# Between two attentions: the feed-forward bias product moved ahead of a transpose, value products cut into smaller pieces, key corrections moved behind the statistics

## What was changed

At the last output of the first attention, TensorE does two tiles of the first value product ahead of the spreading (it was four), and two more tiles and one tile of the second product behind it (it was four); the three tiles left over come after the output. In the list, the bias product stands ahead of the turn under a kind of its own, "b"; half of the value product of pair 2, part 1 follows the turn ("w"), its other half comes before the last key chunk; the feed-forward product comes before key chunk 1, which no longer waits for the addition itself. VectorE takes the low half of key chunk 1 behind the second statistics, and that of chunk 2 behind the normalisation.

```diff
--- before.py
+++ after.py
@@ -309,8 +309,8 @@
         FIRST_Q = [7, 5, 2]
 
 
-        CHAIN = [("v", i) for i in range(2, 9)] + [("k", 0), ("t", 0), ("k", 1), ("f", 0), ("k", 2), ("k", 3),
-                 ("v", 9)]
+        CHAIN = [("v", i) for i in range(2, 9)] + [("k", 0), ("b", 0), ("t", 0), ("w", 0), ("f", 0), ("k", 1), ("k", 2),
+                 ("v", 9), ("k", 3)]
 
 
         AMONG = [("k", 2, 0), ("k", 2, 1), ("k", 2, 2), ("q", 1, 0), ("q", 1, 1)] + [("v", 2, t) for t in range(*VTILES[2])] + [
@@ -1092,8 +1092,7 @@
             normalise(1)
             dve.wait_ge(y_ready, 2 * NT)
             quantise(Y, Z[:, 0], Z[:, 1], NT, xd_ready)
-            for c in range(2):
-                keys1_low(1, c)
+            keys1_low(1, 0)
             for i in range(NT):
                 dve.wait_ge(ff_done, i + 1)
                 nc.vector.scalar_tensor_tensor(out=X[:, i, :], in0=FFBANK[i][:, 0:E], scalar=GATE[:, 2:3], in1=X[:, i, :],
@@ -1101,9 +1100,10 @@
                 dve.wait_ge(ff_added, i + 1)
                 row_stats(2, i)
             variance(2)
-            keys1_low(1, 2)
+            keys1_low(1, 1)
             dve.wait_ge(yt_done, 2)
             normalise(2)
+            keys1_low(1, 2)
             keys1_low(1, 3)
             keys1_low(2, 0)
             queries1_low(0)
@@ -1505,9 +1505,10 @@
                     pe.wait_ge(fwt_evac, 1)
                     pe.wait_ge(kv_hi, 2 * NCH)
                     pe.wait_ge(kv_lo, 2 * NCH)
-                    values1(0, 0)
+                    values1(0, 0, (0, 1))
                     spread(0, L.iters - 1)
-                    values1(0, 1)
+                    values1(0, 0, (2, 3))
+                    values1(0, 1, (4,))
                     output(0, L.iters - 1)
                 else:
                     output_by_head()
@@ -1554,6 +1555,8 @@
                     pe.wait_ge(osb_done[0], L0.iters)
                     pe.wait_ge(xd_ready, 1)
                     turn(Y, BANK[5]).then_inc(yt_done, 1)
+                elif kind == "b":
+
                     pe.wait_ge(x_added[0], L0.iters + NT - 1)
                     pe.wait_ge(ffb_loaded, 16)
                     for t in range(NT):
@@ -1564,15 +1567,19 @@
                         for k in range(KC):
                             last = mm(FFBANK[t][:, 0:E], YT[:, k, P * t:P * t + P], FWT[:, k, :], start=False, stop=k == KC - 1)
                         last.then_inc(ff_done, 1)
+                elif kind == "w":
+                    pe.wait_ge(kv_vout, 9)
+                    values1(2, 1, (4, 5))
+                elif kind == "v" and i == 9:
+                    values1(2, 1, (6, 7))
                 elif kind == "v":
+                    if i == 2:
+                        values1(0, 1, (5, 6, 7))
                     if i >= 3:
 
-                        pe.wait_ge(kv_vout, 9 if i == 9 else i - 2)
+                        pe.wait_ge(kv_vout, i - 2)
                     values1(*divmod(i, NCH))
                 else:
-                    if i == 1:
-
-                        pe.wait_ge(x_added[0], L0.iters + NT - 1)
                     if i >= 2:
 
                         pe.wait_ge(kv_lo, 2 * (NCH + i - 1))
```

## The computation

```python
x = x + tanh(g_xattn[0]) * L0_xattn(layernorm(x), ctx)      # 16 heads of 16, position bias, 1601 keys
x = x + tanh(g_ffn[0]) * (mx_quantize(layernorm(x)) @ mx_quantize(weight).T + bias)   # 256 -> 256, blocks of 32
x = x + tanh(g_xattn[1]) * L1_xattn(layernorm(x), ctx, ctx) # 16 heads of 64, 1601 keys
x = x + tanh(g_ffn[1]) * L1_moe(layernorm(x))               # 8 experts, the top 2 count
```

## The kernel as it stood

| | |
|---|---|
| median of 3 executions | 406.58 us (405.42 to 407.05) |
| the profiled execution's own time | 408.46 us |
| its span, slowest core (4) | 406.6 us |
| spans of cores 0 to 7 | 400.7, 402.3, 402.5, 402.1, 406.6, 402.8, 400.6, 402.7 us |
| mean granted clock of cores 0 to 7 | 0.996, 0.992, 0.992, 0.991, 0.987, 0.991, 0.996, 0.992 |
| busy share, core 4: PE, DVE, ACT, POOL | 94%, 73%, 62%, 41% |
| chain that ended last | PE 71%, DVE 15%, ACT 5%, issue 4%, DMA 4% |

### Its profile

How to read it: one execution, slowest core, us unless ns; L and a number is a source line. 1 busy time by engine, 2 the same in 40 slices (tenths; PEclk the granted TensorE clock), 3 DMA queues, 4 the chain that set the end, 5 groups by cost and what they waited for, 6 DMA issues and landing times.

```text
span 406.6 us, 13809 instructions; the slowest of 8 cores (400.6 to 406.6 us)
## 1 busy us (share of the span) xinstructions
PE 382.5 (94%) x5970; PEld 289.5 (71%) x5970; DVE 298.3 (73%) x572; ACT 253.7 (62%) x477; POOL 165.7 (41%) x162
## 2 busy tenths in 40 slices
PE   5979899999989999879999999999999999999996
PEld 5549554555444586556888898888989867788886
DVE  4859786899926486887978878788786868767443
ACT  2663588778598544867767857678576758334442
POOL 2250130049970400329775654766546586000000
PEclk9889999999999998999999999999999999999999
DMA  7957133223000100410211113111131150000000
GB/s 172 200 109 162 54 105 106 81 65 96 4 2 3 42 2 3 143 43 2 105 42 55 54 44 105 42 63 46 42 107 42 27 183 3 2 0 2 2 2 26
DMA packets 14701, 24.25 MB, mean 60 GB/s; under 512 B 1275, under 2 KB 9852, under 8 KB 14628
## 3 DMA queue, kind: packets, MB, share of 16 engines
q1 hardware_dynamic: 14225, 23.09, 20.4%
q10 hardware_dynamic: 416, 0.28, 0.5%
HBM read 17.37 MB, written 0.26 MB: 43 GB/s over the span
## 4 chain that ended last, share of the span: by engine, by line
PE 71%; DVE 15%; ACT 5%; issue 4%; DMA 4%; SPq 0%; POOL 0%; ACTq 0%; DVEq 0%; POOLq 0%
PE bank L1184 54%; PE bank L1403 13%; DVE MX L898 9%; ACT PB L658 3%; DMA U<-ctx_t 2%; DMA U<-W1H 2%; PE bank L1190 1%; PE bank L1431 1%; DVE U L984 1%; DVE WQ L984 1%; PE bank L1208 1%; PE bank L1565 1%; ACT ACC L551 1%; ACT R L592 0%; DVE X L944 0%
## 5 line engine op out<-in xcount | busy, mean ns | idle before, releaser
L898 DVE TENSOR_REDUCE MX<-bank 128x1 f32<-128x400 f32 (+1 forms) x256 | 133.4, 567 | 45.2 <-PE bank L1184 44.2
L658 ACT ACTIVATE PB<-bank 128x512 f32<-128x512 f32 (+1 forms) x208 | 120.7, 595 | 41.0 <-PE bank L1184 38.3
L530 POOL TENSOR_TENSOR ACC<-ACC,PB 128x512 f32<-128x512 f32 (+1 forms) x77 | 106.4, 1382 | 59.5 <-DVE ACC L969 32.0
L1184 PE MATMUL bank<-U 109*32 109x512 f16 (+2 forms) x920 | 71.3, 359 | 8.0 <-ACT PB L658 2.7
L1184 PEld LDWEIGHTS bank<-U 109*32 109x32 f16 x920 | 26.4, 96 | 35.8 <-ACT PB L658 16.0
L1403 PE MATMUL bank<-PB,U 128*32 128x256 f32 (+2 forms) x520 | 49.3, 379 | 0.2 <-ACT PB L658 0.2
L1403 PE MATMUL bank<-PB,R 128*64 128x256 f32 (+1 forms) x312 | 41.7, 380 | 0.0
L1184 PE MATMUL bank<-QA,R 128*64 128x256 f16 x312 | 39.7, 273 | 0.8 <-ACT PB L658 0.5
L1184 PE MATMUL bank<-QB,R 128*64 128x256 f16 x312 | 39.7, 272 | 0.0
L1184 PE MATMUL bank<-W1H,CTH 128*64 128x128 f16 (+2 forms) x338 | 37.1, 219 | 0.0
L1184 PE MATMUL bank<-W1H,CTL 128*64 128x128 f16 (+2 forms) x338 | 37.1, 219 | 0.0
(11 more groups left out here) (195 smaller groups left out, 768.3 us busy)
## 6 DMA issues: line engine op xcount, KB each, us to landing
S<-w SPq DMA_DIRECT2D x14, 512.0 KB, 4.4
R<-R SPq DMA_DIRECT2D x12, 200.1 KB, 3.1
U<-W1H SPq DMA_DIRECT2D x6, 200.1 KB, 4.7
U<-ctx_t SPq DMA_DIRECT2D x3, 400.0 KB, 9.3
R<-wk SPq DMA_DIRECT2D x2, 512.0 KB, 4.1
R<-wv SPq DMA_DIRECT2D x2, 512.0 KB, 3.2
WQ<-wq SPq DMA_DIRECT2D x2, 512.0 KB, 3.4
WO<-wo SPq DMA_DIRECT2D x2, 512.0 KB, 4.1
```

Source lines behind the costliest of these rows:

```text
L530: nc.gpsimd.tensor_tensor(out=ACC[0:kr, n % 2, :], in0=ACC[0:kr, n % 2, :], in1=PB[0:kr, s % PR, :], op=ALU.add).then_inc(p_added, 1)
L658: nc.scalar.activation(PB[0:kr, s % PR, :], SBANK[s % 2][0:kr, :], ACT.Exp, scale=L.scale).then_inc(exp_done[l], 1)
L898: nc.vector.tensor_reduce(MX[:, i, qt, ch:ch + 1], MBANK[l][c % len(MBANK[l])][:, 0:w], axis=AX.X, op=ALU.max).then_inc(mx_reduced[l], 1)
L1184: last = mm(o[at:to], lhs[:, at:to], rhs, **flags)
```

## On the chip

New time over old: 0.9956, so close to no change.

| | before | after |
|---|---|---|
| median of the comparison | 406.98 us | 404.91 us |
| ratio after to before | | 0.9956, 95% interval 0.9943 to 0.9969 |
| profiled execution's own time / slowest span | 408.46 / 406.6 us | 404.54 / 402.8 us |
| mean granted clock of cores 0 to 7 | 0.996, 0.992, 0.992, 0.991, 0.987, 0.991, 0.996, 0.992 | 0.996, 0.992, 0.996, 0.991, 0.992, 0.996, 0.996, 0.992 |

By the ratio the change takes 1.8 us (1.3 to 2.3) off the 406.6 us. Some executions take over 4% longer, with cores of one die or both at a lower granted clock, and ratios and counts leave them out. The slowest span of the two profiled executions falls by 3.8 us, but 3.4 us of that lie ahead of anything that the diff touches: core 4 before came to the stretch at 138.34 us, core 7 after at 134.99.

A forecast was written before the change was run, and what follows sets the result against it. No engine was taken as full: a chain through VectorE and TensorE sets when the second attention's first scores start. Terms of -1.3 to -1.6 us and half a chance of 0.7 more made about -1.8: 404.8 us, 403.0 to 407.2.

The forecast's parts named there:

- The output 1.0 us earlier, with nothing of it arriving: Last output of the first attention: 18 of 48 value products move behind it, 1.0 us earlier; little of that expected to arrive.
- The feed-forward 1.8 us earlier: Behind the first turn: only 12 value products and the copy to YT delay the feed-forward, starting about 153.6, 1.8 us earlier.
- The gain held up to Y: VectorE's additions and statistics follow the feed-forward, one key half still before normalising; the 1.8 us gain holds up to Y.
- 0.3 to 0.6 us given back: After the second normalisation: the next key product waits for the low half of chunk 2 (1.18 us), giving back 0.3 to 0.6.
- the chain's term: From the feed-forward's earlier start to the second attention, less what is given back: -1.3 to -1.6 us.
- Half a chance of 0.7 us for the clock: Slowest core, clock 0.87 behind the idle time before the turn: filling it may keep full clock; half a chance of 0.7 us.
- The way to a slower kernel that the forecast named: After the second turn: TensorE's wait for chunk 2's low half brings the clock fall there; some 1.5 us lost, 408.1 us.

## Review

### Why the forecast of 1.8 us was met, with two of its terms off

**The main cause.** Before, TensorE stood idle for 0.89 us ahead of the transpose of the quantised Y (the turn), and did the bias product, 1.06 us, between that and the feed-forward, on the path. Now the bias product lies in what was the idle time. From the reciprocals of the last denominators to the first maxima of the second attention a core at full clock needs 27.12 us instead of 27.91: 0.79 us less, and the spans keep it to the end (266.5 us behind the reciprocals instead of 267.3). In three of the eight profiled cores before, the granted clock also fell, 1.6 to 2.3 us behind that idle time; these needed 28.95 us and gain 1.83. With both the bias product and the size of the value pieces put back, idle time (0.90 us), falls (three of eight cores) and the long stretch (27.93 us) all returned, and the kernel took 1.0025 of the time before (1.001 to 1.004). So the new order behind the turn gains nothing by itself. One of the two parts is enough: the bias product ahead with the pieces as before gave 27.12 us, the small pieces with the bias product behind the turn 26.92. Whether the bias product moved alone, in the old order, would have gained as much, no run shows.

**The output 1.0 us earlier, with nothing of it arriving: right.** Counted from the reciprocals, the spreading starts 0.7 us and the output 1.0 us earlier, and the quantised Y is ready at 12.64 us instead of 13.64. The turn starts at 13.89 instead of 13.79, since TensorE comes to it with the bias product only then. With the large pieces alone put back the stretch was the same 27.12 us.

**The feed-forward 1.8 us earlier: right for the core that was read, too much for the chain.** The forecast took its start from core 4, the slowest, where the clock had fallen in the key product ahead of it. Counted from the reciprocals it started there at 17.03 us; on a core at full clock at 16.43, and now at 15.23. So 1.2 us are the chain and 0.6 us are the fall, and the forecast counted those 0.6 us as chain and then the fall once more as a chance. From the turn's own start to the feed-forward, 1.3 us were forecast (152.3 to 153.6) and 1.34 measured.

**The gain held up to Y: right.** The second normalisation writes Y 1.75 us earlier on cores at full clock. It is more than the 1.2 us of the feed-forward's start because the low half of key chunk 1 (1.19 us) no longer stands ahead of the additions to X on VectorE. Before, at full clock, the first addition came straight behind that low half, which had waited 2.43 us for the key product and ScalarE's copy; so this move was part of the gain, and the forecast gave it no term.

**0.3 to 0.6 us given back: too small.** From Y to the low half of keys (2, 0) the gain shrinks from 1.75 to 0.79 us. The key product of (2, 0) waits 0.78 us behind the second turn for the low half of key chunk 2, which VectorE begins only after writing Y. So the chain's term was 0.79 us where 1.3 to 1.6 was forecast (1.8 less 0.3 to 0.6 is 1.2 to 1.5, so the sum was 0.1 too high as well). Putting that half ahead of the normalisation again gave 27.38 us: either place costs about the same, for then the turn waits instead (1.05 us). The way to a slower kernel that the forecast named, a fall of the clock behind this new wait, did not come: the wait is there, and none of the cores fell.

**Half a chance of 0.7 us for the clock: the fall and its end right, the size not settled by the time.** No profiled core fell in this stretch in any of the kernels that close the idle time, and a fall cost 1.04 us on its core. On core 4 the terms that were off cancel: 0.79 and 1.04 make 1.83, where about 1.5 and, at even odds, 0.7 made 1.8. That the sum came out at 1.8 us is luck. The time of the kernel, though, is that of the last of eight cores. Filling the idle time with dummy products removed every profiled fall and the ratio was 0.9997 (0.9987 to 1.0007). On an average core the falls are worth little: the mean of the cores' spans fell by 0.1 us with the idle time filled, by 1.0 us with the bias product moved and the pieces as before, and by 1.3 us with the whole change, each with a standard error of 0.1 to 0.2 us. This is the chain's 0.8 us and a few tenths. By the granted clock about 0.2 falls per core and execution went, fewer than the three of eight in the profile: an estimate, from a mean clock of 0.9943 against 0.9933 and about 0.004 for one fall. The kernel's time moved by more: 1.8 us (1.3 to 2.3) in one comparison and, by a ratio of 0.9962 (0.9948 to 0.9976), 1.5 us (1.0 to 2.1) in another. How much of that the absent falls add through the last core, between about 0.1 and 1 us, stays open; another cause for the rest was not found, but is not excluded.

**The clock fall as seen in the rows.** On core 4 before, the starts of 400-column products lie 0.17 to 0.18 us apart at a granted clock of 1.00 and 0.33 us in the fall: the lower of the two levels, 1.2 GHz, against 2.4.

```profile
153.75 0.34 PE L1184 MATMUL bank<-CTH,W1H 128*128 128x400 f16 x1
153.93 0.33 PE L1184 MATMUL bank<-CTL,W1H 128*128 128x400 f16 x1
...
154.37 0.54 PE L1184 MATMUL bank<-CTH,W1H 128*128 128x400 f16 x1
154.70 0.54 PE L1184 MATMUL bank<-CTL,W1H 128*128 128x400 f16 x1
```

The 0.33 us agrees with the Trainium skill, "TensorE: Matmul & The Clock Gate", section "Wait — 56ns, not 53.3ns?", which puts the distance of two starts at the columns over 1.2 GHz on the low level. The same page, section "A second HAM failure mode: psum-queue depth-cycling", tells of a kernel in which TensorE's short idle times between groups of products let the clock swing between its levels. The 0.89 us here, and what filling it did, are in line with that. It is not a full account: the idle time of 1.13 us before the second turn, in the same kernel, was followed by no fall on any of the five cores that had it.

### What to carry to other kernels

Before a gain is read from the slowest core, look whether a disturbance is part of its rows: count from one event common to all cores, take a core at full clock for the chain, and price the disturbance by itself, for one core and then for the slowest of all. Work moved off the path is best put where the engine waits for its neighbour; two ways of closing the same idle time do not add up (27.12 us in the stretch with both or with the bias product alone, 26.92 with the small pieces alone), so one of them can be left out. When a correction is moved behind a step, look for who waits for the correction: here TensorE took back 1.0 of the 1.75 us.

### What the hardware did that was not expected

The same instructions fell in clock on some cores and not on others: 3 of 8 with an idle time of 0.89 us before the first turn, 3 of 8 again with 0.90 us in the kernel with both parts put back, 0 of 48 in the six profiles in which it was closed. The fall comes late: on core 1 before, TensorE was busy again from 147.77 us, with the turn, and its products grew longer from about 150.1; on core 5 it took 1.6 us. A longer idle time, 1.13 us before the second turn on the five cores at full clock, was followed by none. And a fall of the same kind cost 1.04 us in one order of the work and 1.65 us in the other; what VectorE had to do meanwhile is the likely reason.
